# Weight preparation of a transformer layer: staging buffers, DMA queues and slice sizes

### Which function is being tuned?

```python
def ffn(x, W1, b1, W2, b2):
    def quantize(W):
        gamma = mean(abs(W))
        return clip(round(W / (gamma + 1e-5)), -1, 1)
    h = relu(x @ quantize(W1).T + b1)          # 1024 -> 4096
    return h @ quantize(W2).T + b2             # 4096 -> 1024

x = x + 0.5 * ffn(layernorm(x), ...)
x = x + attention(layernorm(x), Wq, Wk, Wv, Wo)   # 16 heads of 64, sparse mask:
                                                  # own block of 64 and 16 global keys
x = x + 0.5 * ffn(layernorm(x), ...)
# x: (4, 4096, 1024) float32
```

### Which lines change?

Both passes over W1 use two staging buffers instead of three, and issue the loads of even chunks from SyncE and those of odd chunks from ScalarE. The first pass over W2 no longer writes the shared name `wst2`. The projection weights are prepared in 16 slices of 1 MB instead of 8 of 2 MB; they are loaded into one of the `tmps3` slots and cast into the next one, instead of being loaded into `vaug` and cast into a slot.

```diff
             writes=["xgres"], sem="xg")
         ln(xres[0], "xres0", True)
 
-        w1stages = [wstage[0], wstage[1], vaug.bitcast(F32)[:]]
         for c in range(NCH):
-            stg = w1stages[c % 3]
+            stg = wstage[c % 2]
             src = w1t[c * 128:(c + 1) * 128, :]
-            dma(lambda e, stg=stg, src=src: e.dma_start(stg, src), writes=[f"wst{c % 3}"],
-                sem=f"stg{c % 3}")
+            em.op("sync" if c % 2 == 0 else "scalar",
+                  lambda e, stg=stg, src=src: e.dma_start(stg, src),
+                  writes=[f"wst{c % 2}"], sem=f"stg{c % 2}")
             em.op("vector",
                   lambda e, stg=stg, c=c: e.tensor_reduce(
                       gacc1[:, c:c + 1], stg, axis=AX.X, op=ALU.add,
                       apply_absolute_value=True),
-                  reads=[f"wst{c % 3}"], writes=["gacc1"])
+                  reads=[f"wst{c % 2}"], writes=["gacc1"])
         em.op("tensor", lambda e: e.matmul(SA[0:1, 0:NCH], onescol[:], gacc1[:],
                                            start=True, stop=True),
               reads=["gacc1", "onescol"], writes=bk(0))
@@ -816,29 +816,30 @@
               writes=["nthrc"])
 
         for c in range(NCH):
-            stg = w1stages[c % 3]
+            stg = wstage[c % 2]
             src = w1t[c * 128:(c + 1) * 128, :]
             ia, ib = (2 * c) % 3, (2 * c + 1) % 3
             ta, tb = tmps3[ia], tmps3[ib]
-            dma(lambda e, stg=stg, src=src: e.dma_start(stg, src),
-                reads=[f"w1q{c % 3}"], writes=[f"wst{c % 3}"], sem=f"stg{c % 3}")
+            em.op("sync" if c % 2 == 0 else "scalar",
+                  lambda e, stg=stg, src=src: e.dma_start(stg, src),
+                  reads=[f"w1q{c % 2}"], writes=[f"wst{c % 2}"], sem=f"stg{c % 2}")
             em.op("vector",
                   lambda e, stg=stg, ta=ta: e.tensor_scalar(
                       ta, stg, thrc[:, 0:1], None, ALU.is_gt),
-                  reads=[f"wst{c % 3}", "thrc"], writes=[f"tmp{ia}"] + TMPAL[ia])
+                  reads=[f"wst{c % 2}", "thrc"], writes=[f"tmp{ia}"] + TMPAL[ia])
             em.op("vector",
                   lambda e, stg=stg, tb=tb: e.tensor_scalar(
                       tb, stg, nthrc[:, 0:1], None, ALU.is_lt),
-                  reads=[f"wst{c % 3}", "nthrc"], writes=[f"tmp{ib}"] + TMPAL[ib])
+                  reads=[f"wst{c % 2}", "nthrc"], writes=[f"tmp{ib}"] + TMPAL[ib])
             em.op("vector",
                   lambda e, ta=ta, tb=tb: e.tensor_tensor(ta, ta, tb, ALU.subtract),
-                  reads=[f"tmp{ia}", f"tmp{ib}"], writes=[f"tmp{ia}", f"wst{c % 3}done"])
+                  reads=[f"tmp{ia}", f"tmp{ib}"], writes=[f"tmp{ia}", f"wst{c % 2}done"])
             dst = bass.AP(w1q_s.tensor, c * 128 * 512,
                           [[512, 128], [NCH * 128 * 512, 8], [1, 512]])
             em.op("scalar",
                   lambda e, ta=ta, dst=dst: e.dma_start(
                       dst, ta.rearrange("p (jg r) -> p jg r", jg=8)),
-                  reads=[f"tmp{ia}"], writes=["w1q_s", f"w1q{c % 3}"],
+                  reads=[f"tmp{ia}"], writes=["w1q_s", f"w1q{c % 2}"],
                   sem="w1qs", batch=True)
 
         vaug32 = vaug.bitcast(F32)
@@ -851,7 +852,7 @@
                            [[D, 128], [128 * D, 2], [1, D]])
             dma(lambda e, stg=stg, srcw=srcw: e.dma_start(
                 stg.rearrange("p (c e) -> p c e", c=2), srcw),
-                writes=[f"w2stg{i % 2}", "wst2"], sem=f"stg2{i % 2}")
+                writes=[f"w2stg{i % 2}"], sem=f"stg2{i % 2}")
             em.op("vector",
                   lambda e, stg=stg, i=i: e.tensor_reduce(
                       gacc2[:, i:i + 1], stg, axis=AX.X, op=ALU.add,
@@ -929,28 +930,28 @@
         ffn2(xres[0], "xres0", True)
 
 
-        qi = 0
-        for name, win, wscr, scale in (("q", wqt, wq_s, 0.125), ("k", wkt, wk_s, 1.0),
-                                       ("v", wvt, wv_s, 1.0), ("o", wot, wo_s, 1.0)):
-            for half in range(2):
-                srcw = bass.AP(win.tensor, (half * 4) * 128 * D,
-                               [[D, 128], [128 * D, 4], [1, D]])
-                isl = qi % 3
-                slot = tmps3[isl]
-                em.op("scalar", lambda e, srcw=srcw: e.dma_start(
-                    vaug32[:].rearrange("p (c i) -> p c i", c=4), srcw),
-                    writes=["w2stg0", "w2stg1"], sem="stg20")
-                em.op("scalar",
-                      lambda e, scale=scale, slot=slot: e.activation(
-                          slot, vaug32[:], AF.Copy, scale=scale),
-                      reads=["w2stg0", "w2stg1"],
-                      writes=[f"tmp{isl}"] + TMPAL[isl])
-                em.op("scalar",
-                      lambda e, wscr=wscr, half=half, slot=slot: e.dma_start(
-                          bass.AP(wscr.tensor, half * 4096, [[8192, 128], [1, 4096]]),
-                          slot),
-                      reads=[f"tmp{isl}"], writes=[f"{name}_s"], sem="qkvs")
-                qi += 1
+        for qi in range(16):
+            name, win, wscr, scale = [("q", wqt, wq_s, 0.125), ("k", wkt, wk_s, 1.0),
+                                      ("v", wvt, wv_s, 1.0), ("o", wot, wo_s, 1.0)][qi // 4]
+            qr = qi % 4
+            isl = qi % 3
+            osl = (qi + 1) % 3
+            stg = tmps3[isl].bitcast(F32)
+            outb = tmps3[osl][:, 0:2048]
+            srcw = bass.AP(win.tensor, (qr * 2) * 128 * D,
+                           [[D, 128], [128 * D, 2], [1, D]])
+            em.op("scalar", lambda e, stg=stg, srcw=srcw: e.dma_start(
+                stg.rearrange("p (c i) -> p c i", c=2), srcw),
+                writes=[f"tmp{isl}"] + TMPAL[isl], sem="qkvl")
+            em.op("scalar",
+                  lambda e, scale=scale, stg=stg, outb=outb: e.activation(
+                      outb, stg, AF.Copy, scale=scale),
+                  reads=[f"tmp{isl}"], writes=[f"tmp{osl}"] + TMPAL[osl])
+            em.op("scalar",
+                  lambda e, wscr=wscr, qr=qr, outb=outb: e.dma_start(
+                      bass.AP(wscr.tensor, qr * 2048, [[8192, 128], [1, 2048]]),
+                      outb),
+                  reads=[f"tmp{osl}"], writes=[f"{name}_s"], sem="qkvs")
 
         em.op("vector", lambda e: e.engine_nop(),
               writes=["xb", "sq", "wst0", "wst1", "tmp0", "tmp1",
```

### What does the profiler show before the change?

How to read it: one execution, slowest core, us unless ns; L and a number is a source line. 1 busy time by engine, 2 the same in 40 slices (tenths; PEclk the granted TensorE clock), 3 DMA queues, 4 the chain that set the end, 5 groups by cost and what they waited for, 6 DMA issues and landing times.

```text
span 2263.5 us, 22444 instructions; the slowest of 8 cores (2245.8 to 2263.5 us)
## 1 busy us (share of the span) xinstructions
PE 1547.9 (68%) x8676; PEld 728.5 (32%) x8676; DVE 547.2 (24%) x746; ACT 424.4 (19%) x589; POOL 84.8 (4%) x68
## 2 busy tenths in 40 slices
PE   1003032970884798797956987979569879796699
PEld 0001010430444343343532433435424324354243
DVE  5653455000134300202043002020430020204300
ACT  1001000313213220311222303112223021122230
POOL 0000000000003000000030000000300000002000
PEclk7556566995895899898967998989679979897799
DMA  6875688685112045342220454422204544222044
GB/s 205 291 248 186 219 230 236 211 291 186 37 62 89 19 149 158 121 148 76 75 76 2 150 155 137 143 83 75 76 1 151 157 131 144 87 75 75 1 149 149
DMA packets 218496, 297.31 MB, mean 131 GB/s; under 512 B 6164, under 2 KB 194582, under 8 KB 215064
## 3 DMA queue, kind: packets, MB, share of 16 engines
q1 hardware_dynamic: 188056, 253.93, 36.0%
q10 hardware_dynamic: 30336, 41.95, 5.6%
HBM read 262.31 MB, written 33.55 MB: 131 GB/s over the span
## 4 chain that ended last, share of the span: by engine, by line
PE 57%; DMA 22%; DVE 9%; ACT 6%; issue 3%; POOL 2%; SPq 0%; DVEq 0%; ACTq 0%; POOLq 0%
PE PSB L386 17%; PE PSB L341 17%; PE PSB L458 10%; PE PSB L477 5%; DMA vaug<-w2t 4%; DMA w2q_s<-xsq 3%; PE PSB L740 3%; DMA w1b<-w1q_s 2%; POOL psb L593 2%; ACT xsq L211 2%; PE SA L218 2%; DMA w1q_s<-xsq 2%; DMA h<-w1t 2%; DMA w2q_s<-attnf 1%; DMA xres<-xfm 1%
## 5 line engine op out<-in xcount | busy, mean ns | idle before, releaser
L341 PE MATMUL PSB<-xhat,w1b 128*128 128x512 bf16 x2048 | 481.2, 397 | 159.6 <-DMA w1b<-w1q_s 131.0
L386 PE MATMUL PSB<-h,w2b 128*128 128x512 bf16 x2048 | 456.9, 381 | 14.8 <-DMA w2b<-w2q_s 12.3
L341 PEld LDWEIGHTS PSB<-xhat,w1b 128*128 128x128 bf16 x2048 | 203.8, 101 | 418.3 <-issue 203.7
L346 ACT ACTIVATE h<-PSB,b1s 128x512 bf16<-128x512 f32 x256 | 176.5, 689 | 551.5 <-PE PSB L341 297.6
L386 PEld LDWEIGHTS PSB<-h,w2b 128*128 128x128 bf16 x2048 | 195.8, 98 | 258.3 <-issue 33.4
L397 DVE SCALAR_TENSOR_TENSOR xres<-PSB,xres 128x512 f32<-128x512 f32 x64 | 44.3, 692 | 874.9 <-PE PSB L391 774.3
L458 PE MATMUL PSB<-xhat,pjb 128*64 128x512 bf16 x1024 | 229.3, 388 | 11.9 <-DVE xhat L263 11.9
L458 PEld LDWEIGHTS PSB<-xhat,pjb 128*64 128x64 bf16 x1024 | 114.5, 112 | 126.3 <-issue 22.5
L218 PE MATMUL SA<-xsq,onesmean 128*1 128x512 bf16 x96 | 40.9, 603 | 156.7 <-ACT xsq L211 156.7
L211 ACT ACTIVATE xsq<-xres 128x4096 bf16<-128x4096 f32 x12 | 43.4, 3617 | 468.8 <-DMA xres<-xfm 218.7
L477 PE MATMUL PSB<-pjb,xhat 128*64 128x512 bf16 x512 | 113.2, 383 | 4.1 <-DVE vaug L484 4.1
(11 more groups left out here) (123 smaller groups left out, 955.3 us busy)
## 6 DMA issues: line engine op xcount, KB each, us to landing
w1b<-w1q_s SPq DMA_DIRECT2D x64, 1024.0 KB, 6.3
w2b<-w2q_s SPq DMA_DIRECT2D x64, 1024.0 KB, 6.2
vaug<-w2t SPq DMA_DIRECT2D x32, 1024.0 KB, 6.6
h<-w1t SPq DMA_DIRECT2D x12, 2048.0 KB, 10.6
pjb<-wk_s SPq DMA_DIRECT2D x10, 1024.0 KB, 5.9
xres<-xfm SPq DMA_DIRECT2D x8, 1024.0 KB, 7.8
vaug<-w1t SPq DMA_DIRECT2D x4, 2048.0 KB, 15.8
pjb<-wq_s SPq DMA_DIRECT2D x8, 1024.0 KB, 10.4
```

The costliest lines, as they stand in the source:

```text
L341: lambda e, lhs=lhs, c=c, pview=pview: e.matmul(pview, lhs, xhat[:, c * T:(c + 1) * T], start=(c == 0), stop=(c == NCH - 1)),
L346: lambda e, j=j, pview=pview: e.activation(h[:, j * T:(j + 1) * T], pview, AF.Relu, bias=b1s[:, j:j + 1]),
L386: lambda e, buf=buf, c2=c2, pview=pview: e.matmul(pview, buf[:, c2 * 128:(c2 + 1) * 128], h[:, c2 * T:(c2 + 1) * T], start=(c2 == 0), stop ...
```

### What were the times without the change?

| what | value |
|---|---|
| median of 2 runs | 2269.91 us (2266.33 to 2273.48) |
| profiled execution, time | 2265.07 us |
| its span on the slowest core | 2263.5 us |
| TensorE busy | 1547.9 us (68%) |
| VectorE / ScalarE busy | 547.2 / 424.4 us |
| share of transfers in the chain that ended last | 22% |
| 2 MB loads of W1 into h (L788, L823), median to landing | 10.6 us |
| 1 MB loads of W2 (L852, L896), median to landing | 6.6 us |
| cast of a 128x4096 slice (L944) | 3.62 us |
| TensorE idle before the layer norm at 562.90 us | 54.48 us |

### What did the forecast say?

It took transfers and the VectorE and ScalarE passes serving them, not TensorE, as the bound up to 559 us. 17 + 26 - 20 + 48 = 71 us on 2269.9; it stated 2338 us, range 2300 to 2370.

### What happened to the run time?

Slower: a run takes 3.0% more time than it did.

The changed kernel takes 2340.7 us (median of 11 runs; lowest 2334.5) against 2268.16 us for the kernel before (10 runs). The ratio is 1.0305, with a 95% interval of 1.0281 to 1.0328: 72 us slower by these medians.

The account below looks back on a forecast made before the run.

Parts of the forecast that it names:

- W1 quantization: First store of quantized W1 to end of the last: no load a chunk ahead, a pair 31 us instead of 23, 26 us more.
- The premise that the chain runs through transfers and the passes that serve them: Up to 559 us, waits run through transfers and their VectorE and ScalarE passes; TensorE is not the limit.
- The first pass over W1 with two buffers: First sum over W1: 7.5 us a chunk instead of about 6, so 17 us more by the first store.
- First pass over W2: W2 loads: without the shared name two are in flight, taking off 20 us over 16 loads.
- Projection weights: Load, activation and store follow each other strictly: 11.3 us, sixteen times, 180 us instead of 131.9, 48 us more.
- The way to no loss: Rival: W2 saves 35 us, W1 passes plus 15, projection rounds cost only 20, about 2270 us; within 2% given 0.23.

### Why was the prediction right?

The forecast was 2338 us, and its terms add up to 71 us; 2340.7 us was measured, a ratio of 1.0305, which is 69 us (72 us by the medians of all runs). The change makes the kernel slower because two parts of the weight preparation, where transfers and not TensorE set the time, became chains in which one transfer waits for another. The larger one is the preparation of the projection weights: put alone into the kernel before, it gave 2311.6 us, ratio 1.0221, which is 50 us. The other is the issue of half the W1 loads from ScalarE: with all of them back on SyncE in the changed kernel the ratio fell from 1.0305 to 1.0155, which is 34 us. The one part that helps, the shared name taken off the W2 loads, gives 22 us by itself (ratio 0.9903).

The path was forecast as it came, and so were the main causes, but that the total fits within a few us is in part luck. The terms missed by -8, +2, +1 and +5 us against the stretches of the profile, and 6 us came that no term had. Nor do all the terms follow from the forecast's own figures: 1.5 us more for each of eight chunks makes 12 us and not 17, the W1 quantization's 8 us a pair over three and a half pairs makes 28 and not 26, and for the 20 us of the W2 pass and the 5.7 us of a 1 MB load no working is given. The sum on 2269.9 us would also be 2341 us, where 2338 was stated. The premise that the chain runs through transfers and the passes that serve them fails for 28 us before the first load of Wq, where TensorE's first product for tile 0 stands in the chain, in both kernels (398 to 427 us before).

Point by point, each stretch as the median of the eight cores:

- **The first pass over W1 with two buffers, plus 17 us up to the first store.** Right in its mechanism, too large in size: 93.9 became 103.1 us, plus 9.2. The step assumed 7.5 us a chunk, and on the slowest core the reductions do come 7.3 us apart. The last reduction came 11.6 us later (91.59 us instead of 80.03), near the 12 us of that figure. The step also overlooked what came back behind it: on its first operation of the next pass VectorE waited 3.45 us for the reload of chunk 0 before, and only 1.60 us after. Of the 9.2 us the missing third buffer costs 7.4, for with two buffers and all loads on SyncE the first store still goes out at 101.3 us; the place of the odd loads behind the layer norm's last ScalarE operation is left with 1.8 us. The two rows, before and changed:

```profile
88.51 2.35 DVE L826 TENSOR_SCALAR xsq<-h,thrc 128x4096 bf16<-128x4096 f32 x1 [3.45 <-DMA h<-w1t]
```

```profile
98.22 2.35 DVE L827 TENSOR_SCALAR xsq<-h,thrc 128x4096 bf16<-128x4096 f32 x1 [1.60 <-DMA h<-w1t]
```

- **W1 quantization, plus 26 us, since odd loads queue on ScalarE behind the previous chunk's store.** Right: 89.0 became 116.6 us, plus 27.6. A pair of chunks took 32.8 us on the slowest core where 31 was taken, and 25.4 us before where 23 was, so the two errors cancel. The forecast gave part of the blame to even loads that wait for the store two chunks back, as two buffers demand. That part was wrong. With two buffers and all loads issued from SyncE the stretch takes 84.0 us, and there every load still waits for the store two chunks back; so issuing the odd loads from ScalarE is the whole loss. ScalarE could issue the load of chunk 1 only at 105.79 us, behind the store of chunk 0 at 105.31, which had waited for VectorE's work on chunk 0. The load then took 15.87 us, beside that store and the next even load, and VectorE stood idle for 16.52 us. Leaving late and running longer both cost here, and their shares were not separated.
- **First pass over W2, minus 20 us for two loads in flight.** Right: minus 19.2 us in the changed kernel, and minus 16.8 in the kernel before with only the name taken off. The 20 us were a figure without a working.
- **Projection weights, plus 48 us, load, cast and store in strict order.** Right in sum: 131.4 became 184.1 us, plus 52.7. On the slowest core the sixteen loads in the chain sum to 97.7 us, 6.1 each where 5.7 was taken, and the stores to 54.8 us, 3.4 each where 3.5 was. These are means of two phases: while TensorE's product ran, the first five stores took 4.25 to 5.93 us, and the eleven after them 2.65 to 2.73 us. The explanation given was only half of the cause, though. It blamed the load that goes into the slot that the store still reads. Moving the cast by one slot, so that no load waits for the store before it, gained 26 us (157.7 us left). Halving the slices in the kernel before, where no load or cast waits for a store, cost 31 us (162.4 us). Together these are 57 us against the 52.7 of the stretch, a difference that stays open. So the two causes are about equal: a chain closed by a buffer name, and sixteen rounds where there were eight. The arithmetic of the forecast held both, for it took a round of a small slice and multiplied it by sixteen; its words held one.
- **The way to no loss, 35 us saved at W2 and rounds of 9.5 us.** Neither came: the W2 pass saved 19 us, and a round on the slowest core took 186.5 / 16 = 11.7 us.

Outside these stretches 6 us were added that no term had: 4.0 in the second pass over W2, whose code is the same, and 2.0 in the tiles. They are within what differs between cores (130.0 to 139.5 us for that pass before), and with the slot moved or with all W1 loads on SyncE the second pass took 133.5 and 132.8 us again.

The Trainium skill, "DMA: Bandwidth & Descriptors", section "Issuing engines are not separate DMA queues", says that loads issued from several engines run on the same DMA engines and save only the time it takes to issue them. The runs agree that two issuing engines for the W1 loads gave no speed; beyond that, going back to one gave 34 us.

### What carries over to other kernels?

Where an engine also issues transfers, a load placed in its program is only as early as everything ahead of it there; a store that waits for a result holds back every prefetch behind it, and here all loads on one otherwise free engine were 34 us better than loads on two. Before slices are made smaller, price a round with its fixed part, and check that the next load's buffer is not the one that the last store reads. A name shared by several buffers is a hidden wait: taking one off gave 1% with no other edit.

### What did the hardware show that was not expected?

- **Small transfers have a fixed part that the chain pays in full.** The last store of the projection weights took 3.84 us at 1 MB and 2.65 us at 0.5 MB: by these two, 1.5 us do not depend on size. A 2 MB load beside its store took 9.99 us, a 1 MB load beside a store of half the size 6.02 to 6.53 us, which makes 2 to 3 us fixed. A pair of small rounds took 17.9 us where the one large took 14.1, and eight times the difference is 30 us, about the 31 that the stretch grew by. The Trainium skill, "DMA: Bandwidth & Descriptors", section "Latency and other measured facts", speaks of a fixed cost of about 2 us for a transfer; the 1.5 us and the 2 to 3 us here lie on both sides of it.
- **The chain's stores took longer where three loads could be in flight.** In the W1 quantization with three buffers (before, slowest core) the first four stores in the chain took 9.49, 7.60, 8.43 and 7.31 us; with two buffers on one queue 5.49, 6.58, 6.83 and 6.24 us (core 3; another kernel with three buffers took 10.45, 7.02, 7.46 and 6.31 us on that core), and the stretch was 5 us shorter on the median. On the same core only the first store differs by more than 1 us. The stores were what VectorE waited for, and with three buffers more loads could run beside them. That the extra loads are the reason is a guess that no run isolates.
- **Odd cores lost more than even ones.** In the changed kernel the W1 quantization took 120.5 to 121.1 us on cores 1, 3, 5 and 7 and 111.2 to 112.7 us on the others; before, 88.7 to 91.5 and 86.1 to 91.5 us. It came again in the run with the slot moved (118.5 to 119.5 against 110.5 to 111.3 us) and was gone with all W1 loads on SyncE (83.2 to 85.3 against 82.7 to 87.7 us), so it goes with the loads issued from ScalarE. What sets the cores apart was not tried.
